# Attention in a four-layer graph network: a row factor and a normalisation on another engine

**Trace summary.** How to read it: one execution, slowest core, us unless ns; L and a number is a source line. 1 busy time by engine, 2 the same in 40 slices (tenths; PEclk the granted TensorE clock), 3 DMA queues, 4 the chain that set the end, 5 groups by cost and what they waited for, 6 DMA issues and landing times. The chain is left out here.

```text
span 2596.6 us, 39157 instructions
## 1 busy us (share of the span) xinstructions
PE 1961.3 (76%) x12688; PEld 1577.8 (61%) x12689; DVE 1518.8 (58%) x2752; ACT 1130.0 (44%) x2100; POOL 390.7 (15%) x339
## 2 busy tenths in 40 slices
PE   4888869846919736845898479925999995699997
PEld 2455545535914326842387479913988884488887
DVE  7997761353470257653044555566999994455554
ACT  0468870014430126831053357613444442367665
POOL 1000000003010015740010357622000000001010
PEclk9999989957959867977999579956999996699999
DMA  1235553100013015653300445421332220000001
GB/s 49 102 144 215 207 207 127 41 11 23 1 55 120 39 63 158 184 159 126 110 2 4 134 134 168 128 83 58 98 98 87 86 65 13 14 13 24 24 13 40
DMA packets 133360, 222.59 MB, mean 86 GB/s; under 512 B 17565, under 2 KB 98973, under 8 KB 133075
## 3 DMA queue, kind: packets, MB, share of 16 engines
q1 hardware_dynamic: 122119, 190.51, 21.4%
q0 software_dynamic: 11088, 30.03, 3.7%
HBM read 146.27 MB, written 74.24 MB: 85 GB/s over the span
## 5 line engine op out<-in xcount | busy, mean ns | idle before, releaser
L837 PE MATMUL g_ps<-g_at,g_y 128*128 128x512 f16 x1170 | 261.9, 386 | 124.0 <-DMA g_at<-counts_t_high 118.4
L1957 DVE TENSOR_TENSOR e_h_low<-x_feat,e_h_high 128x512 fp32r<-128x512 f32 (+1 forms) x240 | 169.6, 709 | 246.1 <-ACT e_h_high L1882 246.1
L2243 DVE SCALAR_TENSOR_TENSOR att_masked<-dinv_row,att_thr,x_feat 128x512 fp32r<-128x512 f32 x400 | 276.8, 747 | 9.2 <-PEq L2075 3.0
L837 PEld LDWEIGHTS g_ps<-g_at,g_y 128*128 128x128 f16 x1170 | 115.6, 99 | 268.1 <-DMA g_at<-counts_t_high 119.7
L1881 ACT ACTIVATE x_feat<-e_hps,e_b 128x512 f32<-128x512 f32 (+1 forms) x240 | 177.7, 740 | 203.4 <-issue 99.8
L2351 PE MATMUL att_ps<-att_xl_parts,att_masked 128*128 128x260 f32 x1600 | 244.4, 291 | 22.4 <-DVE att_masked L2243 20.9
L2351 PEld LDWEIGHTS att_ps<-att_xl_parts,att_masked 128*128 128x128 f32 x1600 | 211.0, 189 | 40.7 <-DVE att_masked L2243 32.6
L478 DVE TENSOR_TENSOR hot_key<-o_tok,dinv_row x240 | 195.5, 815 | 0.0
L526 PE MATMUL count_ps<-hot_key,hot_lo 128*128 x960 | 176.2, 307 | 18.7 <-DVE hot_key L478 14.8
L1824 PE MATMUL e_yps<-e_w_high,e_h_high 128*128 128x256 f32 (+1 forms) x640 | 182.3, 285 | 2.1 <-DVE e_h_low L1957 2.1
L1824 PE MATMUL e_yps<-e_w_high,e_h_low 128*128 128x256 f32 (+1 forms) x640 | 180.9, 283 | 0.0
(11 more groups left out here) (472 smaller groups left out, 4729.7 us busy)
## 6 DMA issues: line engine op xcount, KB each, us to landing
g_at<-counts_t_high SPq DMA_DIRECT2D x12, 2560.0 KB
x_feat<-counts_high SPq DMA_DIRECT2D x40, 640.0 KB, 4.2
e_w_in<-in_L_ffn_W SPq DMA_DIRECT2D x35, 512.0 KB, 4.0
e_w_in<-in_L_ffn_expert_w SPq DMA_DIRECT2D x56, 256.0 KB, 3.2
counts_t_high<-turn_high SPq DMA_DIRECT2D x20, 640.0 KB, 4.6
counts_t_low<-turn_low SPq DMA_DIRECT2D x20, 640.0 KB, 5.9
counts_high<-count_row SPq DMA_DIRECT2D x20, 640.0 KB, 2.9
counts_low<-count_row SPq DMA_DIRECT2D x20, 640.0 KB, 4.1
```

Source lines behind the costliest of these rows:

```text
L837: pe.matmul(ps[:, k, :], y2[:, part, s, k * P:(k + 1) * P], at[:, b % 2, :, s, :], start=(s == 0 and part == 0), stop=False, skip_group_ch ...
L1957: dve.tensor_tensor(h_parts[i][1][:, v % 2, f, 0:w], h_sb[i][:, f, 0:w], h_parts[i][0][:, v % 2, f, 0:w].bitcast(F32), ALU.subtract).then_ ...
L2243: dve.scalar_tensor_tensor(S[:, n % RING, :], EL[:, it % 2, u - 1, :], thr[:, t, h:h + 1], A[:, t, :], ALU.is_gt, ALU.mult).then_inc(maske ...
```

**Timings so far.**

| | us |
|---|---|
| median of three runs | 2602.74 (2598.84 to 2606.15) |
| the profiled execution | 2598.3 |
| its span, first to last instruction | 2596.6 |
| the loop of the attention's second block | 1807.9 to 2148.8 |
| its last finish | 2149.9 to 2158.8 |

**Reference program.**

```
x = h @ W                       # (N, 64)
el, er = x @ Wl.T, x @ Wr.T     # (N, 4) each
e = exp(leaky_relu(el[src] + er[dst], negative_slope=0.2))
rowsum = segment_sum(e, src)
w = e / max(rowsum, 1e-12)[src]
heads = [segment_sum(w[:, hd:hd+1] * x[dst], src) for hd in range(4)]
out = elu(stack(heads, axis=1) + b).reshape(N, 256)
```

**Patch.** The multiplication with `s_g` leaves the finish; ScalarE does it while it evicts a head, with one copy for each of the four tiles over the first two parts (130 columns), and one plain copy for the other two parts of all four tiles. The multiplication by the reciprocals leaves it too; ScalarE does it with eight copies of 64 columns, one for each tile and head, at the head of `exps`. Two semaphores tie them in: `rs_made` from VectorE's step that makes the factors, which no longer joins, and `fin_scaled` from each of the eight copies, on which the bias step waits. Two `yield` lines now follow each other, so one slot stays empty.

```diff
@@ finish(it), VectorE
-                    sg, sf = (w[:, c * TB:(c + 1) * TB, g * GRP:(g + 1) * GRP] for w in (s_g, s_f))
+                    sf = s_f[:, c * TB:(c + 1) * TB, g * GRP:(g + 1) * GRP]
                     ov = o[:, :, :, :]
                     dve.wait_ge(evicted, it * (GRP + 1) + GRP + 1)
                     own.join(dve.tensor_tensor(ov, pos[:, :, :, 0:DA], pos[:, :, :, DA:2 * DA], ALU.add))
                     yield
-                    own.join(dve.tensor_tensor(ov, ov, sg.unsqueeze(3).to_broadcast([P, TB, GRP, DA]), ALU.mult))
-                    yield
                     own.join(dve.tensor_tensor(ov, ov, pos[:, :, :, 2 * DA:3 * DA], ALU.subtract))
...
-                    own.join(dve.tensor_tensor(rs[:, 1, :, :], rs[:, 1, :, :], sf, ALU.mult))
+                    dve.tensor_tensor(rs[:, 1, :, :], rs[:, 1, :, :], sf, ALU.mult).then_inc(rs_made, 1)
                     yield
-                    own.join(dve.tensor_tensor(fin[:, :, :, :], o[:, :, :, 0:DO],
-                                               rs[:, 1, :, :].unsqueeze(3).to_broadcast([P, TB, GRP, DO]), ALU.mult))
                     yield
+                    dve.wait_ge(fin_scaled, (it + 1) * TB * GRP)
@@ evict(it, u), ScalarE
-                    act.activation(sums[:, it % 2, :, u, :], ps[:, n % 2 * TB:(n % 2 + 1) * TB, 0:PW], ACT.Copy).then_inc(evicted, 1)
+                    banks = ps[:, n % 2 * TB:(n % 2 + 1) * TB, :]
+                    if u == 0:
+                        act.activation(sums[:, it % 2, :, u, :], banks[:, :, 0:PW], ACT.Copy).then_inc(evicted, 1)
+                        return
+                    h = it // NB * GRP + u - 1
+                    for q in range(TB):
+                        t = it % NB * TB + q
+                        act.activation(sums[:, it % 2, q, u, 0:2 * DA], banks[:, q, 0:2 * DA], ACT.Copy,
+                                       scale=s_g[:, t, h:h + 1])
+                    act.activation(sums[:, it % 2, :, u, 2 * DA:PW], banks[:, :, 2 * DA:PW], ACT.Copy).then_inc(evicted, 1)
@@ exps(it), ScalarE
+                    act.wait_ge(rs_made, it + 1)
+                    for q in range(TB):
+                        for u in range(GRP):
+                            act.activation(fin[:, q, u, :], o[:, q, u, 0:DO], ACT.Copy,
+                                           scale=rs[:, 1, q, u:u + 1]).then_inc(fin_scaled, 1)
                     act.wait_ge(fin_done, it + 1)
```

More of the change, by code:

```diff
@@ L2030, in phase_attention @@
     a_in = [sem(f"att_a_in{i}") for i in range(4)]
+    rs_made, fin_scaled = sem("att_rs_made"), sem("att_fin_scaled")
     el_in = [sem(f"att_el_in{i}") for i in range(2)]
```

**Estimate beforehand.** VectorE was taken to bound the attention phase's second block, at 34.66 us a period. Its -14.0 us in the loop and +1.4 in the tail make -12.6, so 2602.74 becomes 2590.1 us; prices' range 2589 to 2594.4, with spread 2585.5 to 2598.

**Effect.** Run time went down by 0.54%.

| | median us | runs | against before, 95% interval |
|---|---|---|---|
| before | 2603.74 (2598.84 to 2606.15) | 4 | |
| changed kernel | 2588.72 (2586.76 to 2591.76) | 4 | 0.9946 (0.9928 to 0.9964) |

The change makes the kernel 0.54% faster, 15.0 us between the medians; the ratio's interval allows 9.4 to 18.7 us. Forecast were 12.6 us and a median of 2590.1. The profiled execution took 2591.76 us, with a span of 2590.1.

A forecast was written before the change was run, and what follows sets the result against it.

The forecast's parts named there:

- VectorE sets the period: Attention phase's second block: VectorE is busy 34.09 of each 34.66 us, so its summed work is the period.
- The three terms in the loop: VectorE, nine times each: s_g step gone -6.6 us, reciprocals product gone -6.5, L2273 no longer joining -0.9; together -14.0.
- The join: VectorE's narrow step L2273 stops waiting for its end: 0.1 us each, nine times 0.9; bounds 0 and 0.9 in all.
- The price of a ScalarE instruction: Scaled copies on ScalarE: 0.19 us fixed each, ends 0.09 and 0.28, plus 0.82 ns an element.
- rival C: Bias step waits longer: copies 0.45 us apart cancel the gain, 0.60 apart give 2615 us; chance 0.04.
- The covers: TensorE's idle time hides evictions 0.78 us longer; four masks, 2.66 us, hide eight copies of 2.1, leaving 0.5.
- Rival B: TensorE becomes the bound: 3 us a period lost at clock or eviction brings 0.5 us back each; 2595 us; chance 0.06.
- rival A: Bias step waits for ScalarE's eight copies, 0.40 us apart: 0.7 us nine times, total 2598.5 us; chance 0.10.
- D: No effect: something the waits don't show sets the period, VectorE idles for the 1.55 us; time 2604 us; chance 0.02.
- The tail: Behind the last product nothing is covered: eviction +0.78 us, s_g -0.73, copies before the bias step +1.35; together +1.4.
- The block's sum: Forecast for the whole change: -14.0 us in the loop and +1.4 in the tail, -12.6 us.

The follow-up runs named there:

- GpSimd's case: Changed kernel with the finish's two additions to the tokens on GpSimd in every period but the last; period 34.36 us, median 2602.7 us, 1.0002 to before.
- small pieces: Changed kernel with each 130-column copy of a head eviction cut in four (33, 33, 33, 31); period 33.5 us, 2598.88 us in one run.
- the second time: The changed kernel, unaltered, timed again in another set of runs; period 33.06 us, median 2590.38 us, 0.9959 to before.
- with both: Changed kernel with the token additions on GpSimd and the last period's evictions and multiplications as before the change; period 34.36 us, median 2599.11 us, 0.9993 to before.

**Why the prediction was right.**

*VectorE sets the period.* Shown, four times. Period lengths follow VectorE's instructions to 0.04 us in the two halves of the change and in the whole, and 0.85 us lost on VectorE at the bias step lengthen the period by 0.88. GpSimd's case fits too: 2.8 us lost less 1.44 of steps gone are 1.4, and the period is 1.3 longer.

*The three terms in the loop, -6.6, -6.5 and -0.9.* Measured with one part alone: 0.75 us nine times, and 0.86 for the other two together. Nine times the whole change's 1.59 is 14.3 against 14.0. The join's 0.12 lies above the 0 to 0.1 that I had given it as bounds.

*The price of a ScalarE instruction.* The copies of 64 were forecast 0.24 us apart and 2.03 in all, and they are. The 130-column ones are 0.25 apart, not 0.30, so the eviction is 1.62 us instead of 1.80, and 0.58 longer than before (1.04) instead of 0.78. The fixed cost that I took from 80- and 256-wide instructions was 0.05 too high for these, and the moved work costs ScalarE 3.2 us a period instead of 3.6. One reading under rival C was wrong: the rows' 256-wide instructions, 0.497 us apart, cost more than its 0.45 as well, not only those of 512 elements and more.

*The covers.* TensorE's wait behind the eviction shows, 0.38 us, and costs nothing, as said; 1.8 us more of it cost nothing either where the clock stayed up. Rival B's price, 0.5 us for 3 us lost, is near the small pieces' 0.2 to 0.5 for 3.5 lost, but it came through the late copies, not through masks that wait for TensorE. The bias step never waits in the loop (rival A), with 0.5 us left: 1.33 us of cover taken away cost 0.85. Rivals B to D didn't come. TensorE's weight loads wait for masks 15.9 us less in nine periods, 1.8 each, where I had said about 2.

*The tail.* The term was +1.4, measured is +2.2. Its own parts are +0.58 for the eviction, -0.73 for s_g and +1.32 for the copies (2145.95 to 2148.03 is 2.08 us, 0.76 before), 1.2 in all. The rest is 0.66 with the lower clock and 0.36 of a gap before L2266, which is 0.50 where it was 0.14. The prediction had neither, and this term was mis-sized by them.

*The block's sum.* -14.3 in nine periods, +2.2 in the tail and +0.6 in the first period make -11.5, the difference of the two blocks (352.0 and 340.5). The +0.6 goes with TensorE's clock again: it is 0.50 when the block starts and rises to full speed 4.7 us behind the first mask before the change, and 6.0 us behind it after, 1.3 us later, which is 0.7 us of TensorE's work. Two more masks then wait for TensorE in the first period, seven instead of five. In the other runs it is one or the other. The clock rises 4.4 and 4.5 us behind the first mask with the reciprocals alone and with the tail as before, and from the first mask to the first finish step it is 34.5 and 34.6 us; in the rest but the one with small pieces it rises after 5.7 to 6.1 us, and that stretch is 35.1 to 35.3. The forecast for the block was -12.6; the 1.1 us between are 0.3 more won in the loop, 0.8 more lost in the tail and the 0.6, so a part of the nearness is luck.

*The median.* The totals moved by 15.0 and, the second time, by 2601.0 - 2590.4 = 10.6 us; the forecast's 12.6 lies between. Over all nine runs of the changed kernel and all 52 of the kernel before the medians are 2589.6 and 2601.0 us, 11.4 apart, which is the block's 11.5. The 15.0 of the first four runs each are larger by chance, and that 2588.7 lies 1.4 us from the forecast of 2590.1 owes something to it.

**What to carry over.**

Look for the stretch in which one engine is busy all the time, count its instructions there, and move the ones that another engine can hide, even where they cost that engine twice as much: 3.2 us more on ScalarE bought 1.6 on VectorE. Then give each moved piece its time by its place in the slow engine's order; an empty slot between asking and using was worth more than half of what the loop gained. Leave the last iteration as it was, since nothing covers it (1.2 us here, too little for the totals to show), and before handing work to an engine that looks free, ask what it shares with the one that it should relieve.

**What wasn't expected of the hardware.**

- GpSimd's work of 6.7 us a period cost VectorE 2.8 us, single masks going from 0.75 to 1.76 us, while ScalarE's additional work cost VectorE nothing that shows (masks of 746 ns before and after). In the last period GpSimd was the one that lost: one step took 7.22 us instead of 1.92.
- TensorE's granted clock fell to its lower level for 3.4 us at a time inside the loop: once in the kernel before (1973.1, the stretch at 0.95 in the earlier trace rows), at the very end of the loop in both profiled executions of the changed kernel and once more in the second, twice with the reciprocals alone, six times with small pieces, four times with the additions on GpSimd and three times with both, where it also fell before the last eviction and stayed down. It never fell with the factor alone, without the empty slot or with the old tail alone. Before each fall TensorE had worked and waited in turn, but it had done so too where no fall came; what decides stays open. Except with small pieces, no period is longer for it: the one before the change stays at 34.66 us and the one in the changed kernel's second execution at 33.06.
- The gap of 0.50 us before L2266 in the tail is there in the two executions of the changed kernel, without the empty slot and with small pieces, and not in either half of the change, with the old tail, or with the additions on GpSimd, whose tail has the changed kernel's own instructions. The profile names only VectorE's own step before it (L2263), which had ended; what it waits for stays open.
